# A context block on one core: exponentials written over the logits in PSUM, 13 slots, additions on GpSimd

## The diff under test

The exponentials are written over the logits in PSUM, so the two buffers for them in SBUF fall away, and one of the two buffers of products with them; the ring gets a 13th slot. A logits buffer is now free for TensorE when its chunk has been pooled, no longer when its exponential is made. GpSimd makes all additions of the context, 32 per sample of 128 x 1024 elements each. ScalarE makes exponentials alone. The first group of sample 0, the last group of each sample and two stores are moved in pieces of 1024 positions. The loops are unrolled, w2 is transposed after chunk 5 of the first sample (before: after chunk 0), and from the second sample on TensorE applies w2 ahead of the first chunk of the next sample, no longer after it.

```diff
-    SLOTS = 12
-    BANK = 512
+    TOTAL = SAMPLES * GROUPS
+    SLOTS = 13
     LOGIT_BUFS = 3
-    EXP_BUFS = 2
+    W2_AT = 5
...
+    def load_in_pieces(j):
+        return j < PER or j % GROUPS == GROUPS - 1
+    def store_in_pieces(j):
+        return j == 0 or j == LAST * GROUPS
...
-        exps = sb("exps", [P, EXP_BUFS, CHUNK])
-        products = sb("products", [P, EXP_BUFS, HALVES, CHUNK])
+        products = sb("products", [P, HALVES, CHUNK])
...
+            def load(j):
+                n, g = divmod(j, GROUPS)
+                s = j % SLOTS
+                if j == 0:
+                    sp.dma_start(xs[:, s, :, 0:BANK], x_v[:, n, :, 0:BANK]).then_inc(first_bank_loaded, DONE)
+                    sp.dma_start(xs[:, s, :, BANK:CHUNK], x_v[:, n, :, BANK:CHUNK]).then_inc(slot_loaded[s], DONE)
+                elif load_in_pieces(j):
+                    sp.dma_start(xs[:, s, :, 0:CHUNK],
+                                 x_v[:, n, :, g * GROUP:g * GROUP + CHUNK]).then_inc(slot_loaded[s], DONE)
+                else:
+                    sp.dma_start(xs[:, s], x_v[:, n, :, g * GROUP:(g + 1) * GROUP]).then_inc(slot_loaded[s], DONE)
+                if load_in_pieces(j):
+                    sp.dma_start(xs[:, s, :, CHUNK:GROUP],
+                                 x_v[:, n, :, g * GROUP + CHUNK:(g + 1) * GROUP]).then_inc(second_loaded[s], DONE)
+            def store(j):
+                n, g = divmod(j, GROUPS)
+                s = j % SLOTS
+                if store_in_pieces(j):
+                    for k in range(PER):
+                        sp.wait_ge(chunk_added, j * PER + k + 1)
+                        sp.dma_start(out_v[:, n, :, g * GROUP + k * CHUNK:g * GROUP + (k + 1) * CHUNK],
+                                     xs[:, s, :, k * CHUNK:(k + 1) * CHUNK]).then_inc(slot_stored[s], DONE)
+                else:
+                    sp.wait_ge(chunk_added, (j + 1) * PER)
+                    sp.dma_start(out_v[:, n, :, g * GROUP:(g + 1) * GROUP], xs[:, s]).then_inc(slot_stored[s], DONE)
+            for j in range(SLOTS):
+                if j == SLOTS - 1:
                     sp.wait_ge(w2_transposed, HALVES * HALVES)
-                load(1, 1, g, 0)
-            stores_and_loads(0, 0, first=LAG)
-            with sp.Fori(0, LAST // ROUND - 1) as i:
-                for j in range(ROUND):
-                    stores_and_loads(i * ROUND + (1 + j), (1 + j) % ROUND)
-            for n in range(LAST - ROUND + 1, LAST):
-                stores_and_loads(n, n % ROUND, end=min(GROUPS, TOTAL - SLOTS + LAG - n * GROUPS))
-            for k in range(PER):
-                sp.wait_ge(last_added[k], HALVES)
-                sp.dma_start(out_v[:, LAST, :, k * CHUNK:(k + 1) * CHUNK],
-                             xs[:, slot(LAST % ROUND, 0), :, k * CHUNK:(k + 1) * CHUNK]).then_inc(first_stored, DONE)
-            for g in range(1, GROUPS):
-                sp.wait_ge(group_added[g], SAMPLES * HALVES * PER)
-                sp.dma_start(out_v[:, LAST, :, g * GROUP:(g + 1) * GROUP],
-                             xs[:, slot(LAST % ROUND, g)]).then_inc(group_stored[g], DONE)
-            sp.wait_ge(first_stored, DONE * PER)
-            sp.wait_ge(group_stored[0], DONE * LAST)
-            for g in range(1, GROUPS):
-                sp.wait_ge(group_stored[g], DONE * SAMPLES)
+                load(j)
+            for j in range(TOTAL):
+                store(j)
+                if j > 0 and j - 1 + SLOTS < TOTAL:
+                    sp.wait_ge(slot_stored[(j - 1) % SLOTS], stores_signalled(j - 1))
+                    load(j - 1 + SLOTS)
...
+            for n in range(SAMPLES):
+                pool.wait_ge(context_ready, n + 1)
+                for k in range(CHUNKS):
+                    for h in range(HALVES):
+                        last = nc.gpsimd.tensor_scalar(resident(n, k, h), resident(n, k, h),
+                                                       context[:, n % ROUND, h:h + 1], None, ALU.add)
+                    last.then_inc(chunk_added, 1)
...
+                if c >= LOGIT_BUFS:
+                    pe.wait_ge(chunk_pooled, c + 1 - LOGIT_BUFS)
...
+                if n > 0:
+                    map_pooled(n - 1)
+                for k in range(CHUNKS):
+                    chunk_logits(n, k)
+                    if n == 0 and k == W2_AT:
+                        transpose_w2()
+            map_pooled(LAST)
...
-                wait(act, chunk_pooled, c + 1 - EXP_BUFS)
-                nc.scalar.activation(exps[:, k % EXP_BUFS, :], logits[:, (r * CHUNKS + k) % LOGIT_BUFS, :], ACT.Exp,
-                                     bias=neg_max[:, r, k:k + 1], scale=-1.0,
-                                     accum_out=sums[:, r, k:k + 1]).then_inc(exp_ready, 1)
+                nc.scalar.activation(logits[:, c % LOGIT_BUFS, :], logits[:, c % LOGIT_BUFS, :], ACT.Exp,
+                                     bias=neg_max[:, n % ROUND, k:k + 1], scale=-1.0,
+                                     accum_out=sums[:, n % ROUND, k:k + 1]).then_inc(exp_ready, 1)
...
-            def add_context(n, r, k, halves=HALVES):
-                act.wait_ge(context_ready, n + 1)
-                added = last_added[k] if halves < HALVES and k < PER else group_added[k // PER]
-                for h in range(halves):
-                    nc.scalar.activation(resident(r, k, h), resident(r, k, h), ACT.Identity,
-                                         bias=context[:, r, h:h + 1], scale=1.0).then_inc(added, 1)
...
-            samples(act, body)
-            chunk_weights(LAST, LAST % ROUND)
-            for k in range(CHUNKS):
-                add_context(LAST, LAST % ROUND, k, halves=HALVES - 1)
+            for n in range(SAMPLES):
+                for k in range(CHUNKS):
+                    chunk_exp(n, k)
+                chunk_weights(n)
...
-                    last = nc.vector.scalar_tensor_tensor(out=products[:, k % EXP_BUFS, h, :],
-                                                          in0=resident(r, k, h), scalar=1.0,
-                                                          in1=exps[:, k % EXP_BUFS, :], op0=ALU.mult, op1=ALU.mult,
-                                                          accum_out=pools[:, r, h, k:k + 1])
+                    last = nc.vector.scalar_tensor_tensor(out=products[:, h, :], in0=resident(n, k, h), scalar=1.0,
+                                                          in1=logits[:, c % LOGIT_BUFS, :], op0=ALU.mult,
+                                                          op1=ALU.mult, accum_out=pools[:, n % ROUND, h, k:k + 1])
...
-            def add_context(n, r, k):
-                dve.wait_ge(context_ready, n + 1)
-                added = last_added[k] if k < PER else group_added[k // PER]
-                nc.vector.tensor_scalar(resident(r, k, 1), resident(r, k, 1), context[:, r, 1:2], None,
-                                        ALU.add).then_inc(added, 1)
+            for n in range(SAMPLES):
+                chunk_min(n, 0)
+                for k in range(1, CHUNKS):
+                    chunk_min(n, k)
+                    if k == CHUNKS - 1:
+                        top(n)
+                    chunk_pool(n, k - 1)
+                    if n == 0 and k == W2_AT + 1:
                         copy_w2T()
-            samples(dve, body)
-            chunk_pool(LAST, LAST % ROUND, CHUNKS - 1)
-            finish_pool(LAST, LAST % ROUND)
-            for k in range(CHUNKS):
-                add_context(LAST, LAST % ROUND, k)
+                chunk_pool(n, CHUNKS - 1)
+                finish_pool(n)
```

More of the change, by code:

```diff
@@ L15, in context_block_kernel @@
     HALVES = C // P
+    BANK = 512
     CHUNK = 1024
@@ L27, in context_block_kernel, with turn, second_pieces, stores_signalled @@
     DONE = 16
-    LAG = 1
-    TOTAL = SAMPLES * GROUPS
     LAST = SAMPLES - 1
-    assert (ROUND * GROUPS) % SLOTS == 0 and (ROUND * CHUNKS) % LOGIT_BUFS == 0
-    assert CHUNKS % EXP_BUFS == 0 and LAST % ROUND == 0
+    W2_AT = 5
     x_v = x.rearrange("n (h p) a b -> p n h (a b)", p=P)
     out_v = out.rearrange("n (h p) a b -> p n h (a b)", p=P)
+    def load_in_pieces(j):
+        return j < PER or j % GROUPS == GROUPS - 1
+    def store_in_pieces(j):
+        return j == 0 or j == LAST * GROUPS
+    def turn(j):
+        return j // SLOTS + 1
+    def second_pieces(j):
+        return sum(1 for i in range(j % SLOTS, j + 1, SLOTS) if load_in_pieces(i))
+    def stores_signalled(j):
+        return DONE * sum(PER if store_in_pieces(i) else 1 for i in range(j % SLOTS, j + 1, SLOTS))
     with ExitStack() as ctx:
@@ L82, in context_block_kernel @@
         w2_copied = sem("w2_copied")
[L83 to L86, removed]
+        first_bank_loaded = sem("first_bank_loaded")
+        slot_loaded = [sem(f"slot_loaded{s}") for s in range(SLOTS)]
+        second_loaded = [sem(f"second_loaded{s}") for s in range(SLOTS)]
+        slot_stored = [sem(f"slot_stored{s}") for s in range(SLOTS)]
```

(134 more changed lines are left out.)

15 lines of the change are left out of this document (3 added, 12 removed).

## What the kernel has to compute

```python
xf = x.reshape(n, c, h * w)
logits = jnp.einsum('ncs,c->ns', xf, w1) + b1
attn = jax.nn.softmax(logits, axis=-1)
pooled = jnp.einsum('ncs,ns->nc', xf, attn)
ctx = jnp.einsum('oc,nc->no', w2, pooled) + b2
return x + ctx[:, :, None, None]
```

## Baseline

| | before |
|---|---|
| median time of three runs | 1321.28 us |
| time of the profiled execution | 1320.31 us |
| its span | 1318.5 us |
| busy: TensorE matmul / VectorE / ScalarE / GpSimd | 1015.7 / 931.7 / 828.4 / 0.7 us |
| share of the DMA data queue (q1) | 98.1% of 16 engines' span |
| mean rate of the DMA engines | 408 GB/s |
| chain that ended last | DMA 64%, PE 12%, DVE 9%, issue 7%, ACT 6% |

### Profiler output for the unedited kernel

One profiled execution on the slowest core, in us unless ns is written; L12 is line 12 of the kernel. 1 busy time (PEld: TensorE's weight loads), 2 busy tenths in 40 slices (PEclk: granted clock), 3 DMA queues, 4 the chain that ended last, 5 costly groups with the idle time before them and its releaser, 6 DMA issues.

```text
span 1318.5 us, 9024 instructions
## 1 busy us (share of the span) xinstructions
PE 1015.7 (77%) x2204; PEld 430.7 (33%) x2204; DVE 931.7 (71%) x1701; ACT 828.4 (63%) x1025; POOL 0.7 (0%) x6
## 2 busy tenths in 40 slices
PE   8987787788788787878788868678878778877830
PEld 4433333333333233333333323233333333333310
DVE  5977677767767776776668677767676677677670
ACT  2367665766667666666657657666576676666661
POOL 0000000000000000000000000000000000000000
PEclk9989899998889998988989999999899899899875
DMA  9949999999999999999999999999999999999979
GB/s 353 416 172 408 424 425 426 427 426 420 427 426 415 427 427 427 416 403 426 400 428 422 420 426 395 427 420 427 385 427 425 384 427 428 417 427 411 427 289 406
DMA packets 73365, 537.62 MB, mean 408 GB/s; under 512 B 4960, under 2 KB 5216, under 8 KB 10080
## 3 DMA queue, kind: packets, MB, share of 16 engines
q1 hardware_dynamic: 72352, 536.89, 98.1%
q10 hardware_dynamic: 960, 0.26, 0.1%
HBM read 268.70 MB, written 268.44 MB: 407 GB/s over the span
## 4 chain that ended last, share of the span: by engine, by line
DMA 64%; PE 12%; DVE 9%; issue 7%; ACT 6%; ACTq 0%; SPq 0%; DVEq 0%
DMA out_dram<-xs 32%; DMA xs<-in_x_dram 31%; PE logits L219 11%; DVE products L323 6%; ACT xs L277 5%; DVE logits L316 3%; DMA xs<-in_L_conv_w_dram 1%; ACT exps L264 1%; PE mapped L230 0%; SPq L137 0%; ACT weights L270 0%; DVE weighted L336 0%; ACTq L37 0%; SPq L154 0%; PE transposed L206 0%
## 5 line engine op out<-in xcount | busy, mean ns | idle before, releaser
L219 PE MATMUL logits<-xs,neg_w 128*128 128x512 f32 x2048 | 994.9, 643 | 225.7 <-DMA xs<-in_x_dram 171.1
L219 PEld LDWEIGHTS logits<-xs,neg_w 128*128 128x128 f32 x2048 | 409.3, 205 | 797.8 <-issue 646.1
L323 DVE SCALAR_TENSOR_TENSOR products<-xs,exps 128x1024 f32<-128x1024 f32 x512 | 604.8, 1220 | 7.8 <-issue 7.8
L277 ACT ACTIVATE xs<-xs,context 128x1024 f32<-128x1024 f32 x496 | 539.2, 1137 | 35.5 <-DVE context L348 35.5
L316 DVE TENSOR_SCALAR_CACHE_REDUCE logits<-logits,neg_b 128x1024 f32<-128x1024 f32 x256 | 330.3, 1290 | 310.6 <-PE logits L219 310.4
L264 ACT ACTIVATE exps<-logits,neg_max 128x1024 f32<-128x1024 f32 x256 | 284.8, 1113 | 362.3 <-DVE logits L316 362.2
L264 ACT ACTIVATION_READ_ACCUMULATOR exps<-logits,neg_max 128x1 f32 x256 | 49.3, 193 | 0.0
L270 ACT ACTIVATE weights<-neg_max,neg_top 128x16 f32<-128x16 f32 x16 | 4.9, 307 | 62.6 <-DVE neg_top L331 62.6
L323 DVE DVE_READ_ACCUMULATOR products<-xs,exps 128x1 f32 x512 | 42.1, 82 | 0.0
L230 PE MATMUL mapped<-pooled,w2T 128*128 128x1 f32 x128 | 18.6, 266 | 29.1 <-DVE weighted L336 29.1
L316 DVE DVE_READ_ACCUMULATOR logits<-logits,neg_b 128x1 f32 x256 | 36.2, 141 | 0.0
(11 more groups left out here) (13 smaller groups left out, 9.0 us busy)
## 6 DMA issues: line engine op xcount, KB each, us to landing
out_dram<-xs SPq DMA_DIRECT2D x127, 2048.0 KB, 15.8
xs<-in_x_dram SPq DMA_DIRECT2D x120, 2048.0 KB, 14.8
xs<-in_x_dram SPq DMA_DIRECT2D x15, 1024.0 KB, 18.5
out_dram<-xs SPq DMA_DIRECT2D x2, 1024.0 KB, 4.8
xs<-in_x_dram SPq DMA_DIRECT2D x2, 512.0 KB, 5.0
xs<-in_L_conv_w_dram ACTq DMA_DIRECT2D x1, 256.0 KB, 10.4
w_cols<-in_L_conv_w_dram ACTq DMA_DIRECT2D x1, 1.0 KB, 4.4
neg_b<-in_L_conv_b_dram ACTq DMA_DIRECT2D x1, 0.5 KB, 6.8
```

What stands on the lines that cost most here:

```text
L219: last = nc.tensor.matmul(logits[:, buf, part], neg_w1[:, h, :], resident(r, k, h, part), start=(h == 0), stop=(h == HALVES - 1))
L277: nc.scalar.activation(resident(r, k, h), resident(r, k, h), ACT.Identity, bias=context[:, r, h:h + 1], scale=1.0).then_inc(added, 1)
L323: last = nc.vector.scalar_tensor_tensor(out=products[:, k % EXP_BUFS, h, :], in0=resident(r, k, h), scalar=1.0, in1=exps[:, k % EXP_BUFS, ...
```

## Measured

The edit cost 15.6% of the run time.

The changed kernel took 1528.66 us (median of four runs, 1528.49 to 1529.07), the kernel before 1321.32 us: 1.156 times as long, with a 95% interval of 1.1545 to 1.1578. It is 207 us slower.

What follows compares the result with a forecast made beforehand. The prediction took the transfers to bound the kernel, with time to win only where DMA engines stand still. It summed 1321.3 - 28.1 + 5.5 + 4 = 1302.7 us and predicted 1302 us, range 1290 to 1317 us.

Steps and rivals of the forecast that it cites:

- I take 1.4 us: The price assumed for one GpSimd addition of the context, for which no row of the profile had a figure.
- 4 us at the end: After the last context: GpSimd's 32 additions at 1.4 us, above 1.28 us each, lengthen the end by about 4 us.
- Over a sample GpSimd has 32 of them against 80 us of transfers, so the middle holds: Middle of the kernel: GpSimd's 32 additions per sample fit within 80 us of transfers, so the transfers' pace stays.
- The way to a slower kernel: GpSimd additions of 2.3 us: the last 32 take 74 us, the start loses its gain, about 1335 us; slower: chance 0.09.
- the 9.7 us at the end: 1260 to 1277.4 us, DMA share 0.44: the 9.7 us lost there go, as four stores cover the last pooling.
- The earlier last load: At the end: the last load is issued one group sooner, helping to win the 9.7 us.
- 5.5 of 18.4 us without transfers: Start, 65 to 90 us: of 14.2 and 4.2 us lost by the DMA engines, some 5.5 us stay.
- 5.0 us for the slot: At the start: the 13th slot gives the queue one more group to load, 5.0 us of work at 420 GB/s.
- the earlier context: At the start: transposing w2 after chunk 5 instead of 0 brings the first context about 5 us sooner.
- VectorE's gap ahead of its second chunk: First sample: a gap of 5.46 us, to be taken away by moving the transposition of w2.
- 28.1 - 5.5 = 22.6 us: Start and end: 28.1 us in which DMA engines stand still, to be won, less 5.5 us that stay.
- ScalarE, now writing exponentials to PSUM, and the longer hold on the logits are off the path: Whole kernel: neither ScalarE's exponentials in PSUM nor logits buffers held longer were to cost time; no term in the sum.

## Looking back

### Why the prediction was wrong

The changed kernel took 1528.66 us against 1321.32 us before, because one addition of 128 x 1024 elements, written as an operation of a tensor with a scalar, takes GpSimd 2.84 us. All 512 of them make 1443 us, more than the 1318 us that the whole kernel had lasted. GpSimd waited only for the first context, 74.9 us, and was busy without a gap until the last store. With half of the additions given to ScalarE and nothing else changed back, the kernel took 1314.67 us. With all of them on ScalarE it took 1305.96 us. With the same additions on GpSimd in another form of instruction, at 1.89 us each, it took 1324.43 us. The kernel before took 1318.62 us beside the first two of these and 1317.4 us beside the third.

Point by point:

- **"I take 1.4 us" for an addition on GpSimd was the step that failed.** The profile before had no row for it; ScalarE did the same in 1.14 us and VectorE in 0.75 us. The number was taken near those two, and it measured 2.84 us. The term that it entered, 4 us at the end, measured 222.7 us over the kernel: 1528.66 us less the 1305.96 us with all additions on ScalarE. "GPSIMD Engine Reference" of the Trainium skill, section 3.1, gives a best case of 1.8 cycles per element, which as an estimate is 1.54 us for this instruction; the measured 2.84 us is nearly twice that.
- **"Over a sample GpSimd has 32 of them against 80 us of transfers, so the middle holds"** had the right comparison. It breaks at 80 / 32 = 2.5 us an addition, and 32 x 2.84 is 91 us. Measured at 1.89 us the middle holds (423 GB/s), at 2.84 us it does not (373 GB/s). With a price that nobody had measured, that threshold belonged in the prediction beside the price.
- **The way to a slower kernel was named**, a dear addition, but priced at 2.3 us and 1335 us and held unlikely. The 1335 us do not follow from the prediction's own terms either: with the 9.7 us at the end won, the last 32 additions 32.5 us longer than the stores, and no gain at the start, they give 1321.3 - 9.7 + 32.5 = 1344 us. An addition under 2.5 us shows only at the start and at the end. Above it, every tenth of a microsecond costs 51 us by an estimate of 512 x 0.1, since all 512 lie on the path; 1399.8 us of additions in place of 1443.4 us made the kernel 42.9 us shorter. The range of 1290 to 1317 us took no account of that edge.
- **The end.** That GpSimd alone needs 32 times its price after the last context was right: at 1.89 us it needed 59.2 us where the stores of a sample need 41.1 us. So even at 1.89 us, with the middle as fast as before, the kernel lay beyond the range. The earlier last load was worth less than said: with all additions on ScalarE 5.1 us without transfers are left of 9.7 us, where the prediction had none left.
- **The start.** 5.5 of 18.4 us without transfers were to remain; 5.0 us for the slot and 5 us for the earlier context leave 8.4 us, and nothing measured stood for the other 2.9 us. With all additions on ScalarE 19.0 us are left. The first context was to come 5 us sooner, and in the changed kernel it came at 76.0 us, against 74.8 us in the kernel before. VectorE's gap ahead of its second chunk shrank only from 5.46 to 3.59 us, as TensorE then waited 1.35 us for x itself. After that VectorE waited 0.2 to 0.4 us at about every second chunk: the logits stay in their buffer until they are pooled, and TensorE, which waited 24.0 us in 26 waits for pooling over the whole kernel, comes late.
- **What the rest of the change was worth.** Without GpSimd's term the prediction had a gain of 28.1 - 5.5 = 22.6 us. With all additions on ScalarE the gain is 12.7 us. By the trace the end gave 4.6 us, the start took 0.6 us, and some 10 us came from the middle, where the rate rose from 419 to 423 GB/s and where the prediction saw nothing to win. That this kernel's 1305.96 us lies in the predicted range is in part luck.
- **"ScalarE, now writing exponentials to PSUM, and the longer hold on the logits are off the path" was right for ScalarE,** and for the hold in the middle, but not at the start, as the waits above show. It passed over what the exponentials in PSUM are for. In the kernel before, with exponentials in SBUF, moving the additions to GpSimd alone gave 1749.83 us (one run): there a product on VectorE took up to 2.13 us and an addition up to 4.97 us. With the exponentials in PSUM both keep to their single durations, 1.22 and 2.86 us at the longest. The additions came to 222.7 us more than in the changed kernel, and the kernel took 221.2 us longer; every addition over 2.9 us overlapped a product. The two kernels differ in the rest of the change too, and no run moved the exponentials alone, but the lengthened additions account for the whole difference.

### What to carry to other kernels

Before work moves to another engine, write down the price at which that engine becomes the limit (here the transfers' time divided by the number of instructions, 80 us / 32), and measure one such instruction in the very form that will be used; a price borrowed from other engines was out by a factor of two. When an engine's busy line is full and its only idle time is at the start, its sum sets the span, whatever the DMA share says. When two engines are to work on SBUF at once, look at the longest duration of each in the trace, not only at the median.

### What the runs showed of the hardware

- **The form of the instruction on GpSimd decides its price.** Adding one value per partition to 128 x 1024 float32 elements took 2844 ns as an operation of tensor and scalar from SBUF, 2766 ns with a constant, and 1894 ns as an operation on two tensors with the value repeated. With twice the elements the first form took 5440 ns: 2.54 ns an element and, by the durations, 0.25 us an instruction.
- **GpSimd and VectorE hinder each other only in some placements.** With x and the exponentials both in SBUF the longest product took 2131 ns beside GpSimd's additions, and the longest addition 4965 ns; with the exponentials in PSUM 1222 and 2862 ns. Of the first kind every addition over 2.9 us (229 of 512) overlapped a product in time, and none of the 168 that overlapped no product was over 2847 ns. The small product of the pooled sums and the weights at the end of a sample still has both inputs in SBUF, and it took 358 ns in the mean in the changed kernel, against 173 ns before, and 1319 ns beside additions twice as wide.
- **A DMA share near 1 is no proof that the transfers are the limit.** It read 0.97 at 373 GB/s while GpSimd set the pace, and 1.01 at 422 to 423 GB/s once it didn't. The GB/s and the time to landing (7.4 us for a store, against 15.9 us before) told the two apart.
- **The rest of the change moved the middle's rate from 419 to 423 GB/s.** It has a 13th slot, no loops and other sizes of loads: each sample's last group comes in two pieces, and of sample 0, which came in pieces as a whole before, only the first two groups and the last one do. Which of them does it was not tried.
